# Weights loaded by rows before x, a first fold summed in all eight banks, and every weight fold ahead of the attention loop

**Profile.** How to read it: one execution, slowest core, us unless ns; L and a number is a source line. 1 busy time by engine, 2 the same in 40 slices (tenths; PEclk the granted TensorE clock), 3 DMA queues, 4 the chain that set the end, 5 groups by cost and what they waited for, 6 DMA issues and landing times.

```text
span 1459.6 us, 43115 instructions; the slowest of 8 cores (1453.6 to 1459.6 us)
## 1 busy us (share of the span) xinstructions
PE 1290.4 (88%) x16873; PEld 817.2 (56%) x17136; DVE 709.5 (49%) x1670; ACT 1044.2 (72%) x1133; POOL 415.1 (28%) x573
## 2 busy tenths in 40 slices
PE   2679999999999999999988999998998898999763
PEld 1336666566656666665555555655555555555431
DVE  2422243333232333333324667667767766667754
ACT  2424777777777777777766888887887788887641
POOL 3200020101010100000003555654564455565531
PEclk9889999999999999999999999999999999999996
DMA  9940011202020211121663122222113211212020
GB/s 191 213 102 4 9 36 43 71 13 69 16 70 22 57 27 47 31 72 30 117 118 110 38 88 74 82 74 88 51 61 117 74 67 60 89 67 89 31 73 29
DMA packets 68583, 99.26 MB, mean 68 GB/s; under 512 B 29488, under 2 KB 47280, under 8 KB 67872
## 3 DMA queue, kind: packets, MB, share of 16 engines
q1 hardware_dynamic: 56384, 82.38, 17.7%
q0 software_dynamic: 11712, 13.06, 6.5%
q10 hardware_dynamic: 288, 1.05, 0.3%
HBM read 76.50 MB, written 33.02 MB: 75 GB/s over the span
## 4 chain that ended last, share of the span: by engine, by line
PE 73%; DVE 9%; issue 7%; ACT 5%; DMA 3%; POOL 2%; DVEq 0%; POOLq 0%; SPq 0%; ACTq 0%
PE fb L370 32%; PE sc L1038 16%; PE av L1068 14%; PE fb L422 4%; ACT p_sb L1055 4%; DMA xst<-x 2%; DVE gt L856 2%; PE av L370 1%; PE sc L370 1%; DVE x L774 1%; PE fb L813 1%; PE fb L738 1%; PE sc L1040 1%; ACT xn L268 1%; POOL x L764 1%
## 5 line engine op out<-in xcount | busy, mean ns | idle before, releaser
L1055 ACT ACTIVATE p_sb<-sc 128x1024 bf16<-128x1024 f32 x1024 | 990.6, 1022 | 282.6 <-PE sc L1040 276.2
L1068 PEld LDWEIGHTS av<-v_sb,p_sb 128*128 128x128 bf16 x8192 | 320.0, 97 | 99.1 <-issue 2.9
L1038 PE MATMUL sc<-q_sb,k_sb 64*128 64x256 bf16 x2048 | 331.0, 272 | 20.6 <-ACT p_sb L1055 18.1
L1068 PE MATMUL av<-v_sb,p_sb 128*128 128x65 bf16 x8192 | 339.1, 193 | 0.9 <-ACT p_sb L1055 0.6
L1040 PE MATMUL sc<-q_sb,k_sb 64*128 64x256 bf16 x2048 | 333.3, 273 | 0.0
L1038 PEld LDWEIGHTS sc<-q_sb,k_sb 64*128 64x128 bf16 x2048 | 144.4, 94 | 89.5 <-issue 53.0
L259 POOL TENSOR_SCALAR rsa<-sta 128x1 f32<-128x1 f32 x32 | 7.2, 226 | 580.7 <-DVE sta L254 426.6
L1040 PEld LDWEIGHTS sc<-q_sb,k_sb 64*128 64x128 bf16 x2048 | 141.1, 94 | 0.1
L370 PE MATMUL fb<-wo_sb,ut 128*128 128x512 bf16 x431 | 121.1, 384 | 10.6 <-issue 7.0
L370 PE MATMUL fb<-bw_sb,x3fm 128*128 128x512 bf16 x427 | 121.2, 381 | 8.1 <-issue 6.0
L370 PE MATMUL fb<-xfm,wq_sb 128*128 128x512 bf16 x449 | 116.2, 383 | 7.3 <-issue 7.2
(11 more groups left out here) (175 smaller groups left out, 1477.8 us busy)
## 6 DMA issues: line engine op xcount, KB each, us to landing
xst<-x SPq DMA_DIRECT2D x64, 512.0 KB, 5.0
out<-y_sb SPq DMA_DIRECT2D x32, 512.0 KB, 3.0
urow<-u_scr SPq DMA_DIRECT2D x30, 256.0 KB, 4.8
u_scr<-u SPq DMA_DIRECT2D x64, 64.0 KB, 2.0
q_scr<-kq SPq DMA_DIRECT2D x32, 128.0 KB, 2.0
q_sb<-q_scr SPq DMA_DIRECT2D x4, 1024.0 KB, 7.6
u_scr<-u_sb SPq DMA_DIRECT2D x8, 512.0 KB, 3.5
wl_sb<-wl POOLq DMA_DIRECT2D x2, 1024.0 KB, 43.9
```

Of the source, the lines that this page charges most:

```text
L1038: t.matmul(sc[slot][:, ci * 256:(ci + 1) * 256], k_sb[0:64, j, c * 128:(c + 1) * 128], qa[0:64], start=True, stop=True, tile_position=(0, 0))
L1055: exp_tok[g] = P.op("S", lambda a: a.activation(ps[:], sc[slot][:], AF.Exp, bias=-SHIFT, scale=1.0), tok, av_tok.get(g - 4))
L1068: r = t.matmul(av[u % 2][:, o:o + 65], ps[:, h * 512 + ci * 256 + qh * 128:h * 512 + ci * 256 + (qh + 1) * 128], v_sb[:, j, c * 130 + h * ...
```

**Old kernel.**

| what | value |
|---|---|
| time, median of 3 runs | 1461.95 us |
| time of the profiled execution | 1461.15 us |
| span of its slowest core (core 4) | 1459.6 us |
| spans of the 8 cores | 1453.6 to 1459.6 us |
| TensorE matmul (PE) busy | 1290.4 us, 88% |
| ScalarE (ACT) busy | 1044.2 us, 72% |
| VectorE (DVE) busy | 709.5 us, 49% |
| GpSimd (POOL) busy | 415.1 us, 28% |
| PE's share of the chain that ended last | 73% |

**Reference program.**

```python
xn = layernorm(x)
q = (xn @ Wq + bq)                      # per head, scaled by 1/8
k = (xn @ Wk + bk) @ Wl + bl
v = (xn @ Wv + bv) @ Wl + bl
attn = softmax(q @ k.T * scale)
out = (attn @ v) @ Wo + bo
x = x + layernorm(out)
x = x + layernorm(ffn(layernorm(x)))    # base_W, shared and routed low-rank experts
```

**Patch.**

- `Wk` and `Wl` come in whole rows: 8 pairs of transfers of 128 rows each, one semaphore for each pair. Then the bias columns, `Wv` in two halves by rows, and `Wq` in two halves by columns.
- The first tile of x is asked for only when the first half of `Wv` has landed.
- The first half of the k fold runs row by row over all eight PSUM banks: when rows k of `Wk` and `Wl` are there, 8 matmuls add their product, one into each bank.
- The other 24 fold groups all stand in front of the loop. The tiles of x are transposed between the groups of the v fold, three to every four groups.
- Queries of pair 0 for the token slices 1 to 3, and the keys of pair 1, move from the opening into the loop's filler.

```diff
-        load_half("wl", wl_sb, "wl", 0)
-        load_half("wkT", wkT_sb, "wkT", 0)
-        load_half("wkT", wkT_sb, "wkT", 1)
+        w_row = []
+        for k in range(NCH):
+            P.dma("G", qrow[k], wkT_sb[:, k, :], dw["wkT"][k * 128:(k + 1) * 128, :])
+            w_row.append(P.dma("G", qrow[k], wl_sb[:, k, :], dw["wl"][k * 128:(k + 1) * 128, :]))
         w_tok["bkv"] = P.dma("G", qw["fk"], bkvb[:], dbcols[:, 8:24])
+        for i, n in enumerate(("wvTa", "wvTb")):
+            w_tok[n] = P.dma("G", qw[n], wvT_sb[:, 4 * i:4 * i + 4, :],
+                             dw["wvT"].rearrange("(k p) o -> p k o", p=128)[:, 4 * i:4 * i + 4, :])
         load_half("wq", wq_sb, "wq", 0)
-        load_half("wvT", wvT_sb, "wvT", 0)
-        load_half("wvT", wvT_sb, "wvT", 1)
-        load_half("wl", wl_sb, "wl", 1)
         load_half("wq", wq_sb, "wq", 1)
...
         def pre_x(seq, t):
-            xq[seq, t] = load_x(seq, t)
+            xq[seq, t] = load_x(seq, t, w_tok["wvTa"] if (seq, t) == (0, 0) else None)
...
                               lambda k: wl_sb[:, k, h * 512:(h + 1) * 512], NCH, evict,
-                              lambda: [w_tok["wl%d" % h], w_tok["w%sT%d" % (n, i // 4)]])
+                              lambda: w_row + ([w_tok["wvTa"], w_tok["wvTb"]] if n == "v" else []))
+
+        def fold_first():
+            toks = []
+            for k in range(NCH):
+                def mm(t, k=k, lo=0, hi=NCH):
+                    for i in range(lo, hi):
+                        r = t.matmul(bank(i), wkT_sb[:, k, i * 128:(i + 1) * 128], wl_sb[:, k, 0:512],
+                                     start=(k == 0), stop=(k == NCH - 1))
+                    return r
+                P.wait("T", w_row[k])
+                if k < NCH - 1:
+                    P.run("T", mm)
+                else:
+                    for i in range(NCH):
+                        toks.append(P.op("T", lambda t, i=i: mm(t, NCH - 1, i, i + 1)))
+            for i in range(NCH):
+                bfree[i] = ev_copy(ev_eng(), wkl_sb[:, i, 0:512], bank(i), toks[i])
+                w_tok.setdefault("wkl0", []).append(bfree[i])
...
-        ln0(0)
-
         def tile0(t):
             ln0(t + 1)
             tr_in(ln_of[0, t], t // 4, t % 4)
 
-        for t in range(4):
-            tile0(t)
+        fold_first()
+        fold_bias("k", 0)
         for i in range(NCH):
-            run(fold_group("k", wkT_sb, wkl_sb, i, 0))
-            tile0(4 + i)
-        fold_bias("k", 0)
-        for sl, t in ((0, 12), (1, 13), (2, 14)):
+            run(fold_group("k", wkT_sb, wkl_sb, i, 1))
+            if i == 6:
+                ln0(0)
+        fold_bias("k", 1)
+        for g in range(2 * NCH):
+            run(fold_group("v", wvT_sb, wvl_sb, g % NCH, g // NCH))
+            if g % 4:
+                tile0(3 * (g // 4) + g % 4 - 1)
+        for h in range(2):
+            fold_bias("v", h)
+        for sl in range(3):
             run(k_group(0, sl, sl, 0))
-            tile0(t)
+            tile0(12 + sl)
         run(q_group(0, 0, 0, 0))
         tile0(15)
         run(k_group(0, 3, 3, 0))
-        for sl in range(1, 4):
-            run(q_group(0, sl, sl, 0))
-        for sl in range(4):
-            run(k_group(0, sl, sl, 1))
-        for i in range(NCH):
-            run(fold_group("v", wvT_sb, wvl_sb, i, 0))
-        fold_bias("v", 0)
         for sl in range(4):
             run(v0_group(sl, 0))
...
         def head_pair(j):
             out = []
             for sl in range(4):
-                out += k_group(0, sl, sl, j) if j > 1 else []
+                out += k_group(0, sl, sl, j) if j > 0 else []
+                if j == 0:
+                    out += q_group(0, sl, sl, 0) if sl > 0 else []
+                    continue
...
         need = {}
+        fold_end()
         for t in range(3):
             add(lambda t=t: pre_x(1, t))
-        filler += head_pair(1)
+        filler += head_pair(0)
+        hp = head_pair(1)
+        filler += hp[:60]
+        for i in range(2):
+            add(lambda i=i: in1_ln(i))
+        filler += hp[60:]
         need[1] = len(filler)
-        for n, wT, dst in (("k", wkT_sb, wkl_sb), ("v", wvT_sb, wvl_sb)):
-            for i in range(NCH):
-                filler += fold_group(n, wT, dst, i, 1)
-                if n == "v" and i in (2, 5):
-                    add(lambda i=i: in1_ln(i // 3))
-            add(lambda n=n: fold_bias(n, 1), 1.0)
-        add(fold_end)
```

More of the change, by code:

```diff
@@ L186, in build_nc @@
         qc = P.new("qc")
-        qw = {n: P.new("q_" + n) for n in ("wq0", "wq1", "wkT0", "wkT1", "wvT0", "wvT1", "wl0", "wl1", "wo",
-                                          "bw", "fk", "fr", "fy")}
+        qw = {n: P.new("q_" + n) for n in ("wq0", "wq1", "wvTa", "wvTb", "wo", "bw", "fk", "fr", "fy")}
+        qrow = [P.new("qrow%d" % i) for i in range(NCH)]
         qx = [P.new("qx%d" % i) for i in range(3)]
@@ L273, in build_nc, with load_x @@
         xload = {"n": 0, "free": [None] * 3}
-        def load_x(seq, t):
+        def load_x(seq, t, *toks):
             slot = xload["n"] % 3
@@ L278, in load_x @@
             return slot, P.dma("Y", qx[slot], xst[slot][:], dx[seq, t * 128:(t + 1) * 128, :],
-                               xload["free"][slot])
+                               xload["free"][slot], *toks)
         xn_free = [None, None]
@@ L513, in mm @@
                 return r
-            tok = P.op("T", mm, w_tok["wl%d" % h], w_tok["bkv"], bfree[b])
+            tok = P.op("T", mm, w_row, w_tok["bkv"], bfree[b])
             o = c0 + 4 * h
@@ L1168, in build_nc @@
             filler.pop(0)[1]()
-        for sem in [qc, *qw.values(), *qx, *qkq, *qvo, *qql, *qkl, *qvl, *qu0, *qus, *qur, *qy]:
+        for sem in [qc, *qw.values(), *qrow, *qx, *qkq, *qvo, *qql, *qkl, *qvl, *qu0, *qus, *qur, *qy]:
             P.wait("Y", (sem, sem[1]))
```

**After the run.** Faster: a run takes 0.91% less time than it did.

| | before | after |
|---|---|---|
| time, median | 1461.63 us (4 runs beside those of after) | 1448.49 us (4 runs, 1447.06 to 1449.32) |
| ratio after / before | | 0.9909, 95% interval 0.9894 to 0.9924 |
| slowest core | core 4, 1459.6 us | core 7, 1447.3 us |
| last tile of x transposed, median of 8 cores | 83.5 us | 115.6 us |
| loop starts (first exponential), median of 8 cores | 124.6 us | 126.9 us |

The kernel is 0.9% faster. One of the four runs of before, 1594.75 us, was in a slower state that some executions of any kernel fall into, and is left out of the ratio. The first half ends where the rows of the feed-forward biases are asked for (`bo_t<-rows`), which is at the border of the two sequences. The differences of the last three rows, +2.3, -18.8 and +3.1, add up to -13.4 us, and the time fell by 13.1.

A forecast was written before the change was run, and what follows sets the result against it. The prediction took DMA to bound the opening up to about 88 us and PE the loop's first half. Gains of 11 us (opening) and 15.5 us (filler) took 1461.95 to about 1436 us, 8 times in 10 within 1425 to 1450.

The forecast's parts named there:

- within 2%: Whole kernel: the case of a time within 2% of before, given chance 0.59; faster by over 2% had 0.37, slower 0.04.
- the two rivals of 1450 us: Loop: ScalarE sets the pace, so less filler buys nothing, chance 0.1; opening: tiles keep 5 us cadence, chance 0.15.
- a gain of 26.5 us: Whole kernel: 11 us from the opening plus 15.5 us from less filler in the loop, taken from 1461.95 us.
- The loop's half: Loop's first half, bound by PE: 9 matmul groups net less filler, 15.5 us saved.
- The price of 1.73 us for 8 matmuls: PE cost of one group, estimated from 16 groups' cadence between 103.36 and 118.33 us; sizes the 9 moved groups.
- The opening's start: Opening: Wk and Wl land at about 35 us, row-wise fold ends near 37, second k half keeps PE busy to 52.
- I estimate 3 us once they are in: Opening: x tiles come every 3 us, not 5, once the weights have landed; tile 15 at about 101 us.
- the forecast gain of 11 us in the opening: Opening: pair 0's last key group and values end near 112 us, with slips 114 or 115, against 126 before.
- tiles keep the 5 us cadence, so the opening ends at 130: Opening: rival in which x tiles still come every 5 us, for a time of 1450 us; chance 0.15.
- half speed: Opening: strongest way to slower; slow row transfers delay all by 28 us, lower clock adds 25, about 1490 us; slower had 0.04.
- the 6.7 of the estimate: Opening's weight loads: about 6.7 us per MB with queues overlapping, from 62 us of 16 engines for 8.39 MB.
- ScalarE's chain: Loop: rival in which ScalarE sets the pace, so cutting filler buys nothing, for 1450 us; chance 0.1.

**Why the prediction was right in direction and 12 us too low.**

The time was forecast at 1436 us within 1425 to 1450, with "within 2%" as the likeliest case. It came out at 1448.49, inside the range near its upper end, where the two rivals of 1450 us stood, and within 2%. The sum itself missed: it forecast a gain of 26.5 us and 13.1 came. The opening gave 13.3 us less than forecast, the loop's first half 3.3 more, and 3.1 were lost behind the border of the sequences.

**The main cause of the outcome.** Nine matmul groups more in the opening than before, and nine fewer in the first half of the loop's filler. The first half of the loop fell from 630.0 to 611.2 us, 18.8 us. The opening took in that work and grew by only 2.3 us (124.6 to 126.9), and 3.1 us were lost behind the border of the sequences. With the moves alone, on the old loads, the first half of the loop fell to the same 611.2 us, but the opening grew by 15.2 and the kernel took 1461.66 us, no gain. The changed kernel's loop starts 12.9 us before that one's (126.9 against 139.8), and this is the gain: by the medians of the cores PE's idle time ahead of the loop was 47.6 us before, 46.5 with the moves alone and 36.5 in the changed kernel. The row-wise fold and the folds between the tiles fill it; which of the two does how much, no run separates.

**The loop's half was counted at 15.5 us and gave 18.8.** The mechanism was right, PE bounds that half. The term left out two bias products, each 0.94 us of PE (32 matmuls of one column), that moved with the folds; with them it is 17.4. The remaining 1.4 us were not followed up. The price of 1.73 us for 8 matmuls is right, but was read wrongly: between 103.36 and 118.33 us before stand 8 fold groups and a bias product, not 16 groups; the 8 groups take 13.8 us, which is 1.73 each.

**The opening's start was sized well.** The estimate had the last rows of the first two weights at 35 us and the first fold done at 37; the last rows were used from 31.16 and the fold was done near 33. The second k half was expected to end at 52 us and was done, with its bias, near 48.5.

**The step that failed: "I estimate 3 us once they are in", the tiles' pace when the weights no longer share the DMA.** The prediction took the old pace of some 5 us per tile for a DMA limit. (The two transposes it cites are 5.8 us apart; over all 16 tiles the old pace was 4.56.) It was 4.26 us in the new kernel, with the DMA at 0.27 to 0.48 of its time from 70 us on. The pace was set by one serial chain for each tile: eviction on VectorE, the statistics queued behind it, three GpSimd operations, the normalisation on ScalarE, the transposes. On core 7 the string took 7.8 us for two tiles, and on cores 0 and 5, at full clock throughout, the pace was 4.00 us. That put the last tile at 115.6 us instead of 101 and the loop's start at 126.9 instead of 112 to 115, and turned the forecast gain of 11 us in the opening into a loss of 2.3. Two runs show the cause. With the statistics alone issued one tile earlier, the loop started at 114.3 us and the kernel took 1434.92 us. With the wait of ScalarE for them removed by leaving the normalisation out, it started at 105.0 us and the kernel took 1429.37. There the transfers kept up with a tile every 2.71 us, so they did not set the pace of 4.26. Asking for x from the start, which moves only the first three tiles, started the loop 2 us later (1451.37 us).

**The rival that came true.** The prediction gave 0.15 to "tiles keep the 5 us cadence, so the opening ends at 130", 1450 us. The opening did end near there, at 126.9 us, for another reason than it had in mind, and the time of 1450 is partly luck: the loop's 3.3 us more and the border's 3.1 us less cancel. The trace of before already pointed to the string, in the waits of the first 125 us (us in total, times, longest):

```profile
POOL rsa L259 <- DVE sta L254: 47.9, 15, 6.3
...
ACT xn L268 <- POOL rsa L261: 38.8, 14, 5.4
PE sc L315 <- ACT xn L268: 35.9, 9, 16.7
DVE sta L250 <- DMA xst<-x: 21.7, 6, 10.6
```

PE waited for ScalarE, ScalarE for GpSimd, GpSimd for VectorE, and VectorE waited only 21.7 us for x, in 6 waits for 16 tiles, 10.6 of them in one wait. No run tests how much of the old pace was the string and how much the DMA, which was full there.

**The rivals that did not.** The rows' transfers did not run at half speed: each pair of 128 rows followed the last by 3.2 us, 6.1 us per MB written against the 6.7 of the estimate. ScalarE's chain did not eat the loop's gain, 18.8 us.

**A loss that was not foreseen, at the border of the sequences.** Behind the border the changed kernel needed 3.1 us more than before, and the four kernels measured beside it 3.0 to 4.8 us more. The highest is the one with the moves alone, so this loss comes with the moved filler and not with the loads. PE's timeline of core 7 before, and then after:

```profile
751.37 1.47 PE L370 MATMUL fb<-wo_sb,bvlb 128*128 128x512 bf16 x6
756.08 2.54 PE L370 MATMUL fb<-wo_sb,bvlb 128*128 128x512 bf16 x6
760.10 0.82 PE L370 MATMUL fb<-wo_sb,bvlb 128*128 128x512 bf16 x3
761.27 0.61 PE L738 MATMUL fb<-identb,urow 128*128 128x128 bf16 x8 [0.35 <-DVE bo_t L700]
```

```profile
740.76 1.47 PE L372 MATMUL fb<-wo_sb,bvlb 128*128 128x512 bf16 x6
743.20 0.82 PE L372 MATMUL fb<-wo_sb,bvlb 128*128 128x512 bf16 x3
749.91 1.01 PE L759 MATMUL fb<-identb,urow 128*128 128x128 bf16 x8 [5.89 <-DVE bo_t L721]
```

The product for the output bias is evicted by an addition that waits for the bias rows, which are asked for at the border (the second at 740.1 us after, with 8.9 us to land). Before, the product's last matmuls came 7.4 us behind the border, at 760.10, when the rows were just landing. After, they came 3.5 us behind it, at 743.20, the eviction could not run, and PE stood 5.89 us with its queue behind the bank. Over the eight cores this wait was 0.35 to 3.67 us before, 4.53 to 7.79 after and 5.09 to 8.03 with the moves alone; the medians are 1.4, 6.0 and 6.6 us. This is read from the traces; no run took the wait away.

**What to carry to other kernels.**

Before a stage is called DMA-bound because the DMA is busy in it, follow one item through it and add up its serial chain; where that chain, divided by the number of items it moves on, is as long as the pace (here 7.8 us over two tiles, 3.9 us for each, against 4.0 on the cores at full clock), faster or earlier transfers change little. In an engine that takes its instructions in order, as VectorE does here, an operation that prepares the next item should stand ahead of evictions that wait for matmuls: here one tile of lookahead more in the statistics was worth 13 us on top of the change's own 13. And work moved from a filled loop to its opening pays only as far as the opening has idle time it can enter.

**What the runs showed of the hardware.**

Transfers of f32 weights cast to bf16 cost slightly less in whole rows. Alone on the DMA, each pair of 128-row pieces (0.52 MB written) came 3.2 us behind the last, 6.1 us per MB, and over the opening the weights' packets took 57.7 us of 16 engines against 62.1 in halves by columns. With x asked for from the start it was 57.1 us (core 3), so the difference is not that of x beside them.

With matmuls of 512 columns, one weight load to each, the starts of the loads at the lower clock stood 0.43 us apart (95.27 to 97.83 us of the changed kernel, core 7). The Trainium skill, page "TensorE: Matmul & The Clock Gate", section "Wait — 56ns, not 53.3ns?", gives 426.7 ns from start to start at 1.2 GHz, and the trace agrees. What had not been expected is how a PE that waits 3 us for one tile can pay again: the 8 matmuls behind gaps of 3.22, 3.15 and 3.0 us (the last in two parts) took 3.3 to 3.6 us instead of 1.89 in the changed kernel's opening on core 7. It is not certain to pay. Behind the same gap of 3.15 us core 0 kept its clock, and so did cores 2 and 5:

```profile
92.81 0.61 PE L317 MATMUL sc<-identb,xn 128*128 128x128 bf16 x8 [3.15 <-ACT xn L270]
93.26 1.89 PE L372 MATMUL av<-wl_sb,wvT_sb 128*128 128x512 bf16 x8
```

The granted clock from 50 to 127 us was 1.00 on cores 0 and 5 and 0.89 to 0.98 on the others, and the loop started at 123.3 and 124.1 us on these two and at 126.4 to 129.1 on the others. So part of the spread between the cores of one execution is this clock.

At the border of the sequences two rows of 1024 f32 values are each copied to all 128 partitions (512 KB written). Over all cores and runs the first took 5.7 to 8.7 us to land and the second, asked for right behind it, 7.2 to 11.2 us, while tiles were being loaded beside them.
